# Two VectorE multiplications moved within the mixes of the first weight chunk

**Trace summary.** The page is one execution under the profiler, slowest core; times in us unless marked ns, Lnnn a source line. Parts: engine busy times, 40 slices in busy tenths (PEclk is TensorE's granted clock), DMA queues, the critical chain, the costliest instruction groups (busy, mean ns, idle before and its releaser), DMA issues.

```text
span 1172.0 us, 14813 instructions; the slowest of 8 cores (1154.4 to 1172.0 us)
## 1 busy us (share of the span) xinstructions
PE 1072.9 (92%) x4823; PEld 482.9 (41%) x4920; DVE 674.8 (58%) x767; ACT 126.7 (11%) x216; POOL 254.3 (22%) x230
## 2 busy tenths in 40 slices
PE   0559997996998989999999999999999999999998
PEld 0124443442443434444444444444444444444443
DVE  2358873757567646665676566556656665665001
ACT  4357884100000000000000000000000000000000
POOL 2212221002212131213111321122112221312122
PEclk9969998997999999999999999999999999999999
DMA  7999973789999989998999899989998899887223
GB/s 191 227 288 334 311 215 123 230 247 315 298 305 315 321 226 289 325 319 257 288 324 308 258 308 325 296 260 321 317 301 268 286 329 308 274 280 261 72 72 108
DMA packets 106268, 313.60 MB, mean 268 GB/s; under 512 B 12112, under 2 KB 13264, under 8 KB 106192
## 3 DMA queue, kind: packets, MB, share of 16 engines
q1 hardware_dynamic: 64800, 234.98, 63.4%
q10 hardware_dynamic: 37008, 67.19, 16.3%
q0 software_dynamic: 4384, 10.49, 6.1%
HBM read 285.34 MB, written 33.55 MB: 272 GB/s over the span
## 4 chain that ended last, share of the span: by engine, by line
PE 41%; DMA 39%; DVE 7%; issue 4%; POOL 3%; SPq 2%; ACT 2%; ACTq 0%; DVEq 0%; POOLq 0%
PE PS L652 31%; DMA STG<-wf 16%; DMA R<-xr 10%; PE PS L606 6%; DMA R<-biasA 5%; DVE WR L506 4%; DMA XN<-xs 3%; POOL R L333 2%; PE PS L622 2%; DMA out<-R 2%; SPq L244 2%; DVE STG L493 2%; DMA STG<-wa 1%; DVE R L513 1%; DMA STG<-xs 1%
## 5 line engine op out<-in xcount | busy, mean ns | idle before, releaser
L652 PE MATMUL PS<-WR,XN 128*128 128x512 bf16 x4013 | 907.4, 380 | 27.3 <-DVE WR L506 11.7
L652 PEld LDWEIGHTS PS<-WR,XN 128*128 128x128 bf16 x4096 | 400.1, 98 | 512.3 <-issue 36.6
L333 POOL TENSOR_TENSOR R<-R 128x512 f32<-128x512 f32 x128 | 190.5, 1490 | 666.5 <-DMA R<-xr 666.5
L513 DVE TENSOR_TENSOR R<-PS,R 128x512 f32<-128x512 f32 x128 | 88.0, 688 | 284.3 <-PE PS L662 171.2
L506 DVE TENSOR_TENSOR WR<-STG 128x1024 bf16<-128x1024 f32 x128 | 173.9, 1359 | 87.3 <-DMA STG<-wf 70.9
L493 DVE TENSOR_TENSOR STG<-STG,BME 128x1024 f32<-128x1024 f32 x128 | 166.6, 1302 | 21.4 <-DMA STG<-wa 19.8
L474 DVE TENSOR_REDUCE MS<-STG 128x16 bf16<-128x1024 int32 x120 | 139.9, 1210 | 17.5 <-DMA STG<-mask 17.2
L606 PE MATMUL PS<-WR,XN 128*128 128x512 bf16 x500 | 123.1, 404 | 8.1 <-DMA WR<-wqk 7.2
L606 PEld LDWEIGHTS PS<-WR,XN 128*128 128x128 bf16 x512 | 52.1, 104 | 72.8 <-issue 21.7
L593 PE MATMUL PS<-SMALL,qm_sb 128*128 128x8 f32 x32 | 6.9, 289 | 59.7 <-ACT WH L354 58.0
L662 PE MATMUL PS<-R,WH 128*128 128x512 bf16 x126 | 48.0, 381 | 0.2
(11 more groups left out here) (47 smaller groups left out, 219.4 us busy)
## 6 DMA issues: line engine op xcount, KB each, us to landing
STG<-wa SPq DMA_DIRECT2D x128, 512.0 KB, 7.6
STG<-wf SPq DMA_DIRECT2D x128, 512.0 KB, 6.4
STG<-mask SPq DMA_DIRECT2D x120, 512.0 KB, 8.3
R<-xr ACTq DMA_DIRECT2D x128, 256.0 KB, 7.9
out<-R ACTq DMA_DIRECT2D x128, 256.0 KB, 6.9
XN<-xs SPq DMA_DIRECT2D x34, 512.0 KB, 11.2
STG<-xs SPq DMA_DIRECT2D x30, 512.0 KB, 8.6
WR<-wqk POOLq DMA_DIRECT2D x8, 512.0 KB, 22.5
```

Source lines behind the costliest of these rows:

```text
L333: g.tensor_tensor(xres(j), xres(j), bias_c(c), op=ALU.add)\
L513: v.tensor_tensor(xres(j), bank(j % 7), xres(j), op=ALU.add)\
L652: return t.matmul(bank(j % 7), xn[:, ti, u % NJ, two, :], wc[:, u % RING, two, :], start=(u % NJ == 0 and two == 0), stop=False)
```

**Starting point.**

- time, median of 3 runs: 1190.08 us (1187.21 to 1193.91)
- profiled execution, span of the slowest core (core 2): 1172.0 us
- spans of the eight cores in that execution: 1154.4 to 1172.0 us
- busy: TensorE, VectorE, GpSimd, ScalarE: 1072.9 (92%), 674.8 (58%), 254.3 (22%), 126.7 us (11%)
- chain that ended last: TensorE 41%, DMA 39%, VectorE 7%, issue 4%
- HBM traffic over the span: 272 GB/s
- one mask multiplication (line 493), one sum (line 506), mean: 1302 ns, 1359 ns

**Reference program.**

```python
xn = _layernorm(x)
# block-masked linear layer: a 32x32 block of weight stays where its mask block has a one
bm = mask.reshape(Nb, BH, Kb, BW).sum(axis=(1, 3)) > 0
w  = (weight.reshape(Nb, BH, Kb, BW) * bm[:, None, :, None]).reshape(N, K)
attn = einsum('bsk,nk->bsn', xn, w) + bias
# linear layer plus a low-rank mixture of 8 experts of rank 16
q, k = xn @ Wq.T, xn @ Wk.T                     # (B, S, 8, 32) each
wt = softmax((q * k).sum(-1) / sqrt(32), axis=-1)
h  = einsum('bsi,eri->bser', xn, A)
ffn = einsum('bsi,oi->bso', xn, W) + b + einsum('bse,bser,eor->bso', wt, h, Bm)
return x + attn + ffn
```

**Change tried.** The two multiplications of h by the turned softmax weights are issued on VectorE behind the mixes of pairs 11 and 13 of chunk 0. Before, they stood behind pairs 8 and 11. TensorE's program, the loads and all semaphores' values stay as they were.

```diff
             for j in range(5, NJ):
                 mix(0, j)
-                if j in (8, 11):
-                    half = 0 if j == 8 else 1
+                if j in (11, 13):
+                    half = 0 if j == 11 else 1
                     v.wait_ge(S["p_tr"], half + 1)
                     v.wait_ge(S["a_h"], 4)
                     hs = WH.ap()[:, half * 1024:(half + 1) * 1024]
                     v.tensor_tensor(hs, hs, bank(7).bitcast(BF16), op=ALU.mult)
```

**Predicted.** Between 242 and 276 us, weight loads, VectorE and TensorE were taken to limit in turn. Regained transfer (3.2 us) and supply (about 1.5 us) would cut TensorE's waits by about 5 us: 1190.1 - 5 = 1185 us, range 1177 to 1193.

**After the run.** New time over old: 0.9938, so faster.

| | before | with the change |
|---|---|---|
| time, median of 8 runs each, taken side by side | 1188.35 us (1185.49 to 1193.91) | 1180.41 us (1177.25 to 1203.05) |
| ratio of times | | 0.9938, 95% interval 0.9912 to 0.9963 |
| profiled execution, slowest core | 1172.0 us (core 2) | 1175.4 us (core 0) |

A forecast was written before the change was run, and what follows sets the result against it.

The forecast's parts named there:

- the likeliest case: Whole kernel's time: within 0.5% of before, chance 0.49, against 0.39 for faster by over 0.5% and 0.12 for slower.
- The change removes both waits: VectorE in chunk 0: the waits for TensorE's turns, 5.98 us after pair 8 and 2.04 us after pair 11, both go.
- The count for the pairs: VectorE: pairs 9 to 11 end near 253 us, pair 13 near 260, behind the turns at 249.5 and 259.6 us.
- The sum: Chunk 0's pair 15: earlier by little more than 3.2 us of lost transfer time and about 1.5 us of thinner supply.
- The first term: Weight loads, 250 to 260 us: 3.2 us of transfer time, lost while no staging slot comes back, is regained.
- The second term: Weight loads up to 270 us: about 1.5 us gained from the thinner supply, 297 GB/s against 311.
- TensorE's waits for mixes: TensorE at the late pairs of chunk 0: its last three waits, 10.8 us together, shrink by about 5 us.
- Loads and TensorE move forward together: After the mixing stretch: most of the 5 us gained there lasts to the kernel's end, 1190.1 to 1185 us.
- The rival: Chunk 1's earlier mask loads crowd residual loads that evictions await; TensorE stalls on its banks, 1196 us; slower had chance 0.12.

**Why the prediction was right, and what its sum left out.**

**The cause of the measured outcome.** In chunk 0 VectorE stood still until TensorE had turned the softmax weights, 5.98 us for the first half on core 2. While it stood no mix gave staging slots back, so no weight load was issued for 8.7 us, and from 250 to 254 us the loads moved 48 GB/s. The change lets VectorE go on: the longest such gap was 5.4 us, and the loads moved 360 GB/s in that stretch. With TensorE turning the first half earlier instead, the first multiplication at its old place and only the second moved, the stage from the first product to the first low-rank product took 49.0 us, nearly as with the change (48.7), against 51.7 before. So the wait, not the place of the multiplication, was the cost. How much it costs goes with how late TensorE is: cores at a granted clock of 0.97 or more gained 3.2 us (1163.2 to 1160.0), cores below it 8.5 us (1181.7 to 1173.2), and the second kind set the time wherever the change was worth 7 to 9 us and the cores are listed. Products added to make TensorE later cost the kernel before 4.6 us (ratio 1.0039, 1.0013 to 1.0065) and left the changed kernel at 0.9930, against 0.9923 without them.

**The forecast of 1185 us (1177 to 1193), faster by 5 us.** Right in direction and range: 1180.41 us, ratio 0.9938 (0.9912 to 0.9963), 7.4 us. It had put the likeliest case within 0.5%, and the ratio is 0.6%, just beyond.

**"The change removes both waits"** (for the two halves of the turned weights) **"from VectorE's path."** Right. The count for the pairs was near (on core 2 the mix of pair 11 ended at 254.1 us and that of pair 13 at 260.2, where 253 and 260 were forecast), and VectorE found both turns done. But the two waits were not alike. With only the second multiplication moved nothing was gained (stage 52.1 us, ratio 0.9991, 0.9970 to 1.0012), since the loads were late by then anyway. With only the first moved the stage lost 2.5 of the 3.0 us and the cores' mean span 1.5 us (ratio 0.9977, 0.9952 to 1.0002), though VectorE then waited up to 4.6 us for the second turn.

**The sum: pair 15 comes earlier by the lost transfer time, 3.2 us, and by about 1.5 us of thinner supply.** The first term was right. On core 2 the loads moved 8.85 instead of 7.94 MB between 240 and 270 us, which is 2.9 us of transfer at 311 GB/s. The second term was wrong. The rates it named, 297 against 311 GB/s over 10 us, give only 0.45 us, and the rate from 260 to 270 us did not rise: on the mean of the cores compared it was 299 GB/s before and 298 with the change. TensorE's waits for mixes in this stage, with 5 us forecast to go, shrank by 2.3 us, from 11.2 us (mean of eight cores) to 8.9 (six cores at clock 0.98 or more).

**"Loads and TensorE move forward together, so I expect most of it to last to the end."** Right: 3.0 us of the stage became 3.2 us of the span on cores at the full clock, and 3.3 us where the first turn was made earlier on a chip with every core at the full clock.

**The step that failed** was one that the prediction did not state: it took every term from a trace in which all cores had a clock near 0.98, and applied the sum to a time set by slower cores. A sign of it was there: the span of that trace was 1172.0 us and the times were 1187 to 1194 us, a gap of 15 us or more. How much that is only later runs told: the changed kernel's profiled execution, at 1175.4 us of span, took 1177.25 us. For cores at the lower clock the sum is too small: in the kernel before with TensorE made later by products that nothing reads, two cores at 0.982 waited 8.62 and 9.43 us for the first turn, and six at 0.954 to 0.961 waited 11.7 to 16.3 us. So 5 us was too much for a full-clock core (3.2 us) and too little for the cores that set the time (8.5 us); the two errors met inside the range, and that the time came out so near was in part luck. The kernel before itself was not traced on a core at the lower clock, so its own wait there is inferred from these.

**The rival, that mask loads for the next chunk start earlier and crowd the residual loads,** did not come: the span after the first low-rank product was 887.9 us on average over the cores before and 886.6 us after.

The Trainium skill says ("Trainium Architecture — The Big Picture", section "Inside one NeuronCore") that engines run their own instruction streams in parallel and meet only at semaphores. The traces agree: a wait of 5.98 us on VectorE held back the weight loads, which SyncE issues and which wait on no semaphore of TensorE, for 8.7 us.

**What to carry to other kernels.**

An engine that frees buffers for the loads should not stand at a wait for another engine while it has freeing work ready: put the wait behind as much of that work as the consumer allows, or have the other engine do its part earlier, which was worth nearly the same here (a stage of 49.0 us against 48.7). Count such a wait by the transfers that stop, not by its own length: 8.0 us of waits were worth 3.0 us of the stage, and of the two the second was worth nothing while the first stood. And before pricing a change from a trace, compare the trace's span with the times. Here a time is some 2 us longer than the longest span of the same execution (1177.25 against 1175.4 us); a gap of 15 us said that the runs that set the time were not like the traced one, and on those the wait between the two engines was worth more (8.5 us against 3.2).

**What the runs showed of the hardware.**

Cores of one die can be granted different clocks in one execution, in pairs. Windows of the kernel before with the late TensorE, core 0 and then core 2, columns as before:

```profile
core 0 of [0, 1, 2, 3, 4, 5, 6, 7], span 1173.0 us
...
100.00:200.00 100.00, 89.44 (x405) 39.71 (x404) 72.09 (x153) 73.31 (x128) 27.20 (x38) 0.97 0.74 233
...
core 2 of [0, 1, 2, 3, 4, 5, 6, 7], span 1180.6 us
...
100.00:200.00 100.00, 99.26 (x388) 43.14 (x394) 68.82 (x146) 66.78 (x117) 24.83 (x36) 0.81 0.72 226
```

Core 2 was granted 0.81 there and 0.79 from 200 to 250 us, core 0 0.97 and 1.00. Cores 2, 3, 6 and 7 came to the first product of the output 12 to 17 us later than cores 0 and 1 (240.7 us on core 2, 224.6 on core 0). On cores 4 and 5 the clock was down later, 0.83 from 200 to 230 us and 0.81 from 230 to 270; they came to it at 228.1 and 228.9 us, had the lower clock within the stage, and waited longest for the first turn, 14.2 and 16.3 us. From 300 to 1100 us, with TensorE 99% busy, cores 0 and 2 both had 1.00. One chip gave two to eight of its cores the lower clock in each of its runs; another gave it to none in the runs compared, and the kernel before took 1189.45 us on the one and 1170.89 us on the other.
